# The low half of each weight pair: one VectorE operation replaced by a ScalarE scaling and a GpSimd subtraction

### What is the reference?

```python
# attention: 128 heads, rope part 64 wide, content part 4 wide
q_r = (x @ Wq_rope).reshape(b, s, N_HEADS, ROPE)
scores = (einsum('bqhd,bkhd->bhqk', q_c, k_c) + einsum('bqhd,bkd->bhqk', q_r, k_r)) / scale
out = einsum('bhqk,bkhd->bqhd', softmax(scores), v_c)
# state space: in_proj_w has 18,560 rows of 512; the first 16,384 are gate and hs
proj = jnp.einsum('bsd,ed->bse', x, in_proj_w)
```

### What does the change do?

VectorE's operation per pair goes. ScalarE writes the high half as before, waits for it, and then multiplies the float32 rows by the same scale in place. GpSimd waits for both and subtracts the high half from the scaled rows, ahead of the store. Loads, stores and values are the same.

```diff
@@ GpSimd, step(pr, k), after the block of bc rows
+                    pool.wait_ge(pair_hi, pr * 2 + 2)
+                    alone(pool, m.held)
+                    nc.gpsimd.tensor_tensor(pair_p[k % 2][:, :, 1, :], pair_raw[k % 2][:, :, :],
+                                            pair_p[k % 2][:, :, 0, :], ALU.subtract).then_inc(pair_lo, 1)
                     pool.wait_ge(pair_lo, pr + 1)
                     alone(pool, m.held)
                     pool.dma_start(m.pair_cut[ds(pr, 1)].rearrange("a p x -> (a p) x"),
@@ ScalarE, high_pair(pr, k)
                     nc.scalar.activation(pair_p[k % 2][:, :, 0, :], pair_raw[k % 2][:, :, :], ACT.Copy, scale=WS
+                                         ).then_inc(pair_hi, 1)
+                    act.wait_ge(pair_hi, pr * 2 + 1)
+                    nc.scalar.activation(pair_raw[k % 2][:, :, :], pair_raw[k % 2][:, :, :], ACT.Copy, scale=WS
                                          ).then_inc(pair_hi, 1)
@@ VectorE
-                def low_pair(pr, k):
-                    dve.wait_ge(pair_hi, pr + 1)
-                    nc.vector.scalar_tensor_tensor(pair_p[k % 2][:, :, 1, :], pair_raw[k % 2][:, :, :], WS,
-                                                   pair_p[k % 2][:, :, 0, :], ALU.mult, ALU.subtract
-                                                   ).then_inc(pair_lo, 1)
-
@@ VectorE, step(pr, k), after the maxima
-                    low_pair(pr, k)
```

### What did one profiled run look like?

How to read it: one execution, slowest core, us unless ns; L and a number is a source line. 1 busy time by engine, 2 the same in 40 slices (tenths; PEclk the granted TensorE clock), 3 DMA queues, 4 the chain that set the end, 5 groups by cost and what they waited for, 6 DMA issues and landing times.

```text
span 2680.5 us, 49745 instructions
## 1 busy us (share of the span) xinstructions
PE 2423.5 (90%) x14783; PEld 1224.1 (46%) x14783; DVE 1648.1 (61%) x2277; ACT 1423.2 (53%) x2074; POOL 1244.6 (46%) x1259
## 2 busy tenths in 40 slices
PE   5799999999999978798998998998998998989969
PEld 3244444444444424354555454454554554544544
DVE  4355655555566646566576576666665675765746
ACT  3355555555555541476376366375474563663742
POOL 2255455555555551066165274273362571661651
PEclk8799999999999988999999999999999999999989
DMA  4688888888888871154054153252251351450620
GB/s 107 196 218 236 234 237 233 238 242 232 235 232 234 239 213 46 50 136 126 20 138 108 32 136 90 61 132 73 67 144 47 88 136 35 117 125 20 134 60 32
DMA packets 398198, 367.31 MB, mean 137 GB/s; under 512 B 248930, under 2 KB 284338, under 8 KB 398146
## 3 DMA queue, kind: packets, MB, share of 16 engines
q1 hardware_dynamic: 365474, 252.87, 38.1%
q0 software_dynamic: 32672, 113.79, 13.2%
HBM read 178.86 MB, written 81.79 MB: 97 GB/s over the span
## 4 chain that ended last, share of the span: by engine, by line
PE 33%; issue 8%; POOL 6%; ACT 6%; DVE 4%; ACTq 1%; POOLq 1%; DVEq 0%
PE bank L1504 16%; PE bank L1642 10%; POOL g_t L2077 3%; ACT acum_slot L1708 2%; PE bank L1535 2%; POOL gated L2087 2%; DVE conv L1858 2%; PE bank L1524 2%; ACT y L1713 1%; ACT gated_h L1819 1%; ACT acum_slot L1705 1%; DVE gated L2047 1%; PE bank L1670 1%; DVE gated_l L2055 1%; PE bank L1626 1%
## 5 line engine op out<-in xcount | busy, mean ns | idle before, releaser
L1504 PE MATMUL bank<-xT_hi,w_pair 128*128 128x512 f16 x2048 | 654.1, 387 | 42.7 <-DVE conv L1858 42.7
L937 ACT ACTIVATE probs<-bank 128x512 f32<-128x512 f32 x512 | 304.9, 597 | 373.5 <-PE bank L856 368.6
L1858 DVE SCALAR_TENSOR_TENSOR conv<-bank,chan,conv 128x510 f32<-128x510 f32 (+2 forms) x480 | 352.1, 745 | 227.9 <-ACT conv L1682 201.1
L2077 POOL TENSOR_TENSOR g_t<-acum_slot,cb_diag 128x512 f32<-128x512 f32 x256 | 319.5, 1269 | 295.1 <-ACT acum_slot L1708 273.6
L1504 PE MATMUL bank<-xT_lo,w_pair 128*128 128x512 f16 x1024 | 395.9, 387 | 0.0
L989 DVE TENSOR_REDUCE neg_max<-bank 128x2 f32<-128x512 f32 x512 | 324.2, 685 | 115.9 <-PE bank L837 115.3
L1504 PEld LDWEIGHTS bank<-xT_hi,w_pair 128*128 128x128 f16 x2048 | 204.2, 100 | 292.7 <-issue 46.8
L1642 PE MATMUL bank<-wout,gated_h 128*128 128x512 f16 x1024 | 305.8, 380 | 18.4 <-DVE gated_l L2055 18.4
L2095 POOL TENSOR_TENSOR sq_sum<-sq_sum,y 128x512 f32<-128x512 f32 x128 | 163.2, 1275 | 196.1 <-ACT y L1713 195.9
L975 DVE SCALAR_TENSOR_TENSOR q_l<-bank,q_h 128x512 f16<-128x512 f32 x128 | 87.8, 686 | 196.6 <-ACT q_h L910 196.6
L837 PE MATMUL bank<-key_m,q_b 89*128 89x256 f16 x1024 | 169.7, 277 | 43.0 <-DMA q_a<-q_l 19.0
(11 more groups left out here) (214 smaller groups left out, 4218.8 us busy)
## 6 DMA issues: line engine op xcount, KB each, us to landing
acum_slot<-acum_rows SPq DMA_DIRECT2D x128, 512.0 KB, 4.1
pair_raw<-_L_attn_b_in_proj_w_dram POOLq DMA_DIRECT2D x64, 512.0 KB, 5.8
pair_cut<-w_pair POOLq DMA_DIRECT2D x64, 512.0 KB, 3.6
rope_raw<-in_L_attn_a_Wq_rope_dram SPq DMA_DIRECT2D x64, 256.0 KB, 5.4
out_raw<-L_attn_b_out_proj_w_dram POOLq DMA_DIRECT2D x64, 256.0 KB, 6.5
q_b<-q_h SPq DMA_DIRECT2D x128, 128.0 KB, 2.4
q_a<-q_h SPq DMA_DIRECT2D x128, 128.0 KB, 2.4
q_a<-q_l SPq DMA_DIRECT2D x128, 128.0 KB, 2.5
```

The source lines that it names most:

```text
L937: nc.scalar.activation(probs[u][:, :, :].rearrange("p e q -> p (e q)"), st_bank[u % 2][:, :], ACT.Exp, scale=EXP_SCALE).then_inc(exp_done, 1)
L1504: last = nc.tensor.matmul(b_proj[z][h][:, :], x, w_, start=i == 0, stop=i == len(passes) - 1)
L1858: nc.vector.scalar_tensor_tensor(acc[:, :, back:], src[:, :, 0:256 - back], chan[:, ds(t0, 1), 3 - back], acc[:, :, back:], ALU.mult, ALU. ...
L2077: nc.gpsimd.tensor_tensor(g_t[e][:, :], acum_k[k][:, e, h * HALF:(h + 1) * HALF], cb_diag[:, 4 * h:4 * h + 4, :].rearrange("p t l -> p (t ...
```

### What were the times without the change?

| | |
|---|---|
| time, median of 3 runs | 2684.2 us (2679.03 to 2690.38) |
| profiled execution, its own time and its span | 2682.07 us, 2680.5 us |
| TensorE, busy over the span | 2423.5 us, 90% |
| VectorE, ScalarE, GpSimd, busy over the span | 61%, 53%, 46% |
| TensorE busy from 200 to 1000 us (attention) | 750.35 of 800 us, granted clock 0.99 |
| ScalarE, VectorE, GpSimd busy in it | 452.63, 466.39, 437.58 us |
| DMA share in it | 0.83 |
| high half on ScalarE (L922), low half on VectorE (L980), x64 | 1049 ns, 1215 ns median |
| GpSimd subtraction of 128x512, fp16 from float32 (L762) | 1155 ns mean |
| TensorE idle before the scores for the maxima (L837), all of the run | 43.0 us, of it for the moves of the queries (q_a<-q_l) 19.0 us |
| VectorE's maxima (L989), x512 | 681 ns median, idle before them 115.3 us for TensorE |
| GpSimd idle before the store of a pair (L796) | 304.3 us, of it for the low half 297.1 us |
| moves of the queries (q_a<-q_l), 128 KB, issue to landing | 2.5 us median; 5.5 us at the most between 520 and 566 us |

### What happened to the run time?

Change in run time: +5.3%.

| | before | after |
|---|---|---|
| time, median (4 runs each) | 2683.28 us (2679.03 to 2690.38) | 2827.51 us (2813.71 to 2837.16) |
| ratio, 95% interval | 1 | 1.0531 (1.048 to 1.0582) |
| profiled execution, span | 2680.5 us | 2812.2 us |
| TensorE busy, and the rest of the span | 2423.5 and 257.0 us | 2470.6 and 341.6 us |
| mean granted clock of TensorE | 0.970 | 0.952 |

The change costs 5.3%, and all of it in the attention: its last score tile comes 131.6 us later, and the spans differ by 131.7 us. Of that, 47.1 us are matmuls that took longer, and 84.6 us are TensorE's added idleness (341.6 less 257.0).

The account below looks back on a forecast made before the run. TensorE was taken to bound the attention loop, busy 750.35 of 800 us. With 11 to 14 us won in steps with bc rows and 2 us lost elsewhere, 2684 less about 10 gave 2674 us, range 2660 to 2692.

Parts of the forecast that it names:

- The removed VectorE operation gives nothing directly: Attention loop: the 1.22 us per pair taken off VectorE lies off TensorE's path, so it saves no time directly.
- The added ScalarE operation costs nothing: ScalarE's exponentials: the added 1.05 us ends about when the seventh was to start anyway; cost nothing, or 0.1 us.
- GpSimd's subtraction takes 2.3 us: GpSimd, ahead of the pair's store: 2.3 us; store 1.5 to 2.5 us earlier in ordinary steps, 2.5 later with bc rows.
- In the bc steps the later store clears a collision with the last move: 16 steps with bc rows: a later store ends TensorE's wait for the last query move, 11 to 14 us gained.
- In the other steps the moves have some 5 us: Other 48 steps: store and next load fall among query moves with some 5 us until TensorE needs them; 2 us lost.
- slow case: 48 steps without bc rows each wait 0.5 us for queries: 24 us lost against 11 won, 2697 us; slower: 0.12.

### Why was the prediction wrong?

**The outcome, 2827.51 us against a forecast of 2674, has one main cause: transfers that GpSimd's program starts went out ahead of transfers that TensorE waits for.** With the low half off VectorE, GpSimd mostly had a pair's halves ready when SyncE began to issue the six moves of the queries (128 KB each, one set per step, and TensorE waits for the last of them), and sent the 512 KB store and the next 768 KB of loads out ahead of them or among them. With all operations of the change kept and only this store and these loads held back behind the moves again (the store 1.7 us behind the last one, 0.5 before the change), the kernel took 2665.38 us, ratio 0.9942 (0.9924 to 0.996).

- *The removed VectorE operation gives nothing directly.* That agrees with the traces, though no run took it out alone: the maxima went on waiting for TensorE, 115.3 us before and 246.7 us after, and with store and loads held the ordinary steps took about 13.4 us, as before.
- *The added ScalarE operation costs nothing.* Right, and shown: alone it gave 2686.15 us, ratio 1.0007 (0.9992 to 1.0021). It took 1.06 us, the sixth exponential ended at 614.77 us in one step, and ScalarE still waited 0.64 us for TensorE before the seventh.
- *GpSimd's subtraction takes 2.3 us; the store goes out 1.5 to 2.5 us earlier in ordinary steps, 2.5 us later in those that also cut bc rows (the bc steps, one in four).* The 2.3 us hold: 2.14 in the median. The places hold only in part. Measured from the last move, the store went from 0.5 us behind to 4.2 us ahead in the median of the ordinary steps, 4.7 us and not 2.5: a step in which TensorE waits issues its next moves later, while GpSimd goes on. For the same reason it stood 1.5 us behind in only 6 of the 15 bc steps between 150 and 1060 us (609.12 against 607.65 us in one), and 3.1 to 5.5 us ahead in the other nine.
- *In the bc steps the later store clears a collision with the last move, for 11 to 14 us.* With the store and loads held, 4.3 us behind the last move in these steps, the kernel came out 16 to 18 us under the one before (2683.57 times 1 - 0.9942 is 15.6 us by the ratio, 2683.57 - 2665.38 is 18.2 us by the medians), no bc step between 200 and 1000 us waited for the moves, and the wait for them fell from 24.3 us in all (19.0 and 5.3) to 12.8 us. But the later store is not alone in it. Before the change the ordinary steps had the store 0.5 us behind the last move as well and hardly ever waited; what the bc steps had besides was a 256 KB store and a 256 KB load of bc rows, ahead of the last move at 539.38:

```profile
538.13 0.61 POOL L749 DMA_DIRECT2D bc_cut<-dt_w  x1 [0.78 <-POOL dt_w L762]
538.78 0.54 POOL L746 DMA_DIRECT2D bc_raw<-_L_attn_b_in_proj_w_dram  x1
```

  With store and loads held, these two stood behind the last move too. So the trace of before already pointed to transfers ahead of a move costing what a store just behind it did not. Which of the shifts cleared the wait was not tested.
- *In the other steps the moves have some 5 us, which "holds mostly", 2 us lost.* **This is the step that failed.** The slack was about right: TensorE ran out of other work some 4 to 6 us after the last issue. The landing time, for which the forecast had no number, was not: the longest landing read from the trace of before, 5.5 us between 520 and 566 us (7.1 us over the whole run), came from a step with the pair's store and loads behind the last move, and the change puts them ahead of it. Measured, a move took up to 9.6 us to land (4.7 us in the median, 2.5 before), and more than twenty single waits of TensorE were 2 to 5.7 us instead of the 0.5 us that even the forecast's slow case allowed.
- *Its slow case, 2697 us, had the right mechanism and the wrong size:* it summed 48 short waits and no second cost. The waits were up to eleven times as long, though not in all steps: a long wait shifts TensorE and SyncE's next moves back, while GpSimd has gone on, so that in the next ordinary step the store stands some 7 to 10 us ahead of the last move. In none of the 15 steps between 200 and 1100 us in which it stood 6 us or more ahead did TensorE wait for the moves. The time from one step's last move to the next one's lay between 13.0 and 19.5 us, 15.9 in the mean, where before it was 13.7 us.
- *The cost that no term named: the clock.* After an idle stretch of 4.17 us for the query moves the granted clock was 0.72 in the mean of 6 us, and matmuls took 0.63 us instead of 0.38. In all, TensorE was busy for 2470.6 us instead of 2423.5: 47.1 of the 131.7 us between the two spans are these slower matmuls, the other 84.6 us are added idleness. With store and loads held it was busy for 2423.3 us. The Trainium skill, "TensorE: Matmul & The Clock Gate", section "HAM oscillation — how this bites in real kernels", describes the same pattern in a loop that waits for DMAs and pays for it a second time in a lower clock; this trace agrees.

Within the cause, the runs split it only in part. With the loads held until the next step, GpSimd's store slipped back with them, to 0.3 us ahead of the last move, and the kernel took 2674.08 us, 8.7 us over the 2665.38 us with both held. With the store held and the loads 1.9 us ahead of the last move it took 2725.82 us, 60.4 us over; with both well ahead, 2827.51 us, 162.1 us over; with the store 4.0 and the loads only 0.8 us ahead, 2829.84 us. So loads ahead of the moves cost by themselves, and a store some 4 us ahead in addition costs about 100 us more. What such a store costs with the loads behind the moves, no run shows. With the loads alone ahead TensorE waited 64.5 us for the query moves (53.3 and 11.2) and from 200 to 1000 us the clock stayed at 1.00; with both it waited 123.3 us (108.3 and 15.0) and the clock was 0.94. So the waits grow with what stands ahead, and the clock fell to 0.94 or 0.95 only in the kernels with many long waits (0.98 to 1.00 in the others). Why 1.25 MB ahead are so much worse than 768 KB is not explained: which transfer the DMA engines serve when was not looked into.

The moves come from SyncE, the store and loads from GpSimd, and yet one delays the other. The Trainium skill, "DMA: Bandwidth & Descriptors", section "Issuing engines are not separate DMA queues", says that transfers of all engines end up on the same DMA engines and interleave. The trace agrees in that one engine's transfers delay the other's: with GpSimd's store and loads ahead, the median landing of SyncE's moves went from 2.5 to 4.7 us.

### What carries over to other kernels?

An operation moved to an idle engine also moves what that engine does next. If that is a DMA issue, list every transfer that a critical engine waits for in the same stretch, and ask whether the moved one now stands ahead of it; an early transfer that nobody needs yet is best held back by a wait until the urgent ones are out (here one wait per step, 2827.51 to 2665.38 us). Holding one transfer also shifts those behind it in the same engine's program, so read their places again before you say what a run has shown. A collision seen once with the bulk behind the urgent transfer is no bound for the case with the bulk ahead; and a wait of several microseconds on TensorE is to be priced with the lower clock behind it.

### What did the runs show of the hardware that was not expected?

- With the store some 4 us ahead of the last query move, loads issued 0.8 us ahead of that move cost as much (2829.84 us) as 3.5 us ahead (2827.51 us). And in the changed kernel a store 6 us or more ahead of it was followed by no wait at all, in 15 steps. The loss does not grow with the distance.
- While TensorE stood still from 640 to 643 us, the DMA share was 1.09 but only 212 GB/s moved; in another stretch of the same kernel, 613 to 616 us, a share of 0.98 moved 301 GB/s. A high DMA share does not say how much arrives. Why was not looked into.
- ScalarE's load did not matter by itself: 64 operations of 1.06 us added there, and nothing else, gave 2686.15 us against 2683.57. That 64 operations of 1.22 us went from VectorE brought nothing that the traces show; no run tried it alone.
